# A vision-transformer layer: roots of the norms with scale and offset on ScalarE, and finer waits in the out-projection

### Which function is being tuned?

```python
h = patches @ W.T + b
z = (h - mean(h)) / sqrt(var(h) + 1e-5)          # layer norm
xn = layer_norm(z) * gamma + beta                # a second norm, of z
Q, K, V, gate = xn @ WQ.T + bQ, ..., silu(xn @ Wg.T + bg)   # 16 heads of 64
# per token: state = alpha * state + k v^T ; o = q state
h = h + z + (o * gate) @ WO.T + bO
x3 = (h - mean(h)) / sqrt(var(h) + 1e-5)
combine = top_8_of_32(sigmoid(x3 @ gate_w.T), best 4 of 8 groups)
out = h + sum_e combine_e * down_e(silu(gate_e(x3)) * up_e(x3)) + shared experts
```

### What was edited?

VectorE no longer adds eps before a root: ScalarE takes the root of the variance with eps as its bias, and where two roots are wanted, of the variance times 1 + eps with eps squared as bias, as a second activation. The two constants are set once at the start. Three places of TensorE's order change: the last mixing of values comes after the first eighth of the out-projection; the turn of the projection's output goes half by half, each half after its own copy; and the router's product waits for one rounding copy of two, with the wait for the other moved to the turn of the router's weights, which writes the other bank.

```diff
+        eps, eps_squared = small[:, 184:185], small[:, 185:186]
...
-                if last:
-                    mix_values(STEPS * q + STEPS - 1)
...
             def turn_y(b):
-                pe.wait_ge(s_y_copied, 2 * (b + 1))
                 if b == 0:
                     pe.wait_ge(s_v_copied, STEPS * CH // 2)
                     pe.wait_ge(s_gated, STEPS * CH // 2)
                 else:
                     pe.wait_ge(s_h2_done, 2 * b)
-                turn_tokens(y_ch, s_y_turned)
+                for m in range(KD):
+                    pe.wait_ge(s_y_copied, 2 * b + m + 1)
+                    for g in range(GROUPS):
+                        at = (g % 2) * D + m * P
+                        mm = pe.transpose(bank[2 + g // 2][0:GT, at:at + P],
+                                          y_ch[:, m * BT + g * GT:m * BT + (g + 1) * GT], ident[:, :])
+                mm.then_inc(s_y_turned, 1)
...
             def route(b):
                 pe.wait_ge(s_x3_copied, 2 * (b + 1))
-                pe.wait_ge(s_x3_hi, 2 * (b + 1))
+                pe.wait_ge(s_x3_hi, 2 * b + 1)
...
                 pe.wait_ge(s_comb_done, i + 1)
+                pe.wait_ge(s_x3_hi, 2 * BLOCKS)
...
-            out_project(0)
+            out_project(0, range(1))
+            mix_values(STEPS * CH // 2 - 1)
+            out_project(0, range(1, CH))
...
+            dve.memset(eps, EPS)
+            dve.memset(eps_squared, EPS * EPS)
...
                 ins.then_inc(s_agg, 1)
-                dve.wait_ge(s_agg, b + 1)
-
-
-                dve.tensor_scalar(ve[:, 0:GROUPS], mv[:, :, 1], EPS, None, ALU.add)
-                dve.tensor_scalar(ve[:, GROUPS:2 * GROUPS], mv[:, :, 1], 1.0 + EPS, EPS * EPS,
-                                  ALU.mult, ALU.add).then_inc(s_veps, 1)
...
                 ins.then_inc(s_agg, 1)
-                dve.wait_ge(s_agg, KEPT + 1)
-                dve.tensor_scalar(late_ve[:, 0:LATE], late_mv[:, :, 1], EPS, None, ALU.add)
-                dve.tensor_scalar(late_ve[:, LATE:2 * LATE], late_mv[:, :, 1], 1.0 + EPS, EPS * EPS,
-                                  ALU.mult, ALU.add).then_inc(s_veps, 1)
...
                 ins.then_inc(s_agg2, 1)
-                dve.wait_ge(s_agg2, b + 1)
-                dve.tensor_scalar(ve[:, 0:GROUPS], mv[:, :, 1], EPS, None, ALU.add).then_inc(s_veps2, 1)
...
+            def roots(dst, moments, n, done):
+
+                act.activation(dst[:, 0:n], moments[:, :, 1], ACT.Sqrt, bias=eps[0:GT, :])
+                act.activation(dst[:, n:2 * n], moments[:, :, 1], ACT.Sqrt, bias=eps_squared[0:GT, :],
+                               scale=1.0 + EPS).then_inc(done, 1)
+
             def root(b):
-                act.wait_ge(s_veps, b + 1)
-                act.activation(sd, ve, ACT.Sqrt).then_inc(s_std, 1)
+                act.wait_ge(s_agg, b + 1)
+                roots(sd, mv, GROUPS, s_std)
...
             def late_root():
-                act.wait_ge(s_veps, KEPT + 1)
-                act.activation(late_sd, late_ve, ACT.Sqrt).then_inc(s_std, 1)
+                act.wait_ge(s_agg, KEPT + 1)
+                roots(late_sd, late_mv, LATE, s_std)
...
             def root_2(b):
-                act.wait_ge(s_veps2, b + 1)
-                act.activation(sd[:, 0:GROUPS], ve[:, 0:GROUPS], ACT.Sqrt).then_inc(s_std3, 1)
+                act.wait_ge(s_agg2, b + 1)
+                act.activation(sd[:, 0:GROUPS], mv[:, :, 1], ACT.Sqrt, bias=eps[0:GT, :]).then_inc(s_std3, 1)
```

More of the change, by code:

```diff
@@ L258, in build @@
         mv = small[0:GT, 24:24 + GROUPS * 2].rearrange("p (g n) -> p g n", g=GROUPS)
-        ve = small[0:GT, 32:32 + 2 * GROUPS]
         sd = small[0:GT, 40:40 + 2 * GROUPS]
@@ L270, in late @@
             return small[0:GT, at:at + n]
+        eps, eps_squared = small[:, 184:185], small[:, 185:186]
         late_stat = [stat, late(72, 6 * GROUPS).rearrange("p (g n) -> p g n", g=GROUPS)]
         late_mv = late(96, 2 * LATE).rearrange("p (g n) -> p g n", g=LATE)
-        late_ve, late_sd = late(112, 2 * LATE), late(128, 2 * LATE)
+        late_sd = late(128, 2 * LATE)
         late_inv = late(144, 2 * LATE)
@@ L383, in build @@
         s_agg = sem("agg")
-        s_veps = sem("veps")
         s_std = sem("std")
@@ L390, in build @@
         s_agg2 = sem("agg2")
-        s_veps2 = sem("veps2")
         s_std3 = sem("std3")
```

### Where does the old version spend its time?

One profiled execution on the slowest core, in us unless ns is written; L12 is line 12 of the kernel. 1 busy time (PEld: TensorE's weight loads), 2 busy tenths in 40 slices (PEclk: granted clock), 3 DMA queues, 4 the chain that ended last, 5 costly groups with the idle time before them and its releaser, 6 DMA issues.

```text
span 742.8 us, 17368 instructions
## 1 busy us (share of the span) xinstructions
PE 728.4 (98%) x5786; PEld 711.4 (96%) x5786; DVE 552.4 (74%) x1375; ACT 368.8 (50%) x783; POOL 371.6 (50%) x375
## 2 busy tenths in 40 slices
PE   8899999999999999999999999999999999999998
PEld 7789999999999998999999999999999999999997
DVE  7986778777777773389978677686867768677786
ACT  6676222122222224876656564655656465565643
POOL 5719999935737418767733334333333333333332
PEclk9999999999999999999999999999999999999999
DMA  7401665525133301001255443444434444354323
GB/s 277 177 1 59 208 220 193 185 108 192 62 113 122 136 2 43 1 2 38 76 189 182 162 145 104 148 171 163 131 110 166 164 164 119 116 178 164 123 67 108
DMA packets 43729, 94.49 MB, mean 127 GB/s; under 512 B 4640, under 2 KB 22176, under 8 KB 43680
## 3 DMA queue, kind: packets, MB, share of 16 engines
q1 hardware_dynamic: 43248, 93.06, 36.1%
q10 hardware_dynamic: 432, 0.79, 0.3%
HBM read 75.25 MB, written 18.58 MB: 126 GB/s over the span
## 4 chain that ended last, share of the span: by engine, by line
PE 92%; DVE 3%; DMA 2%; ACT 1%; issue 1%; POOL 0%; ACTq 0%; SPq 0%; DVEq 0%
PE bank L554 16%; PE bank L556 15%; PE bank L555 15%; PE bank L926 11%; PE bank L928 11%; PE bank L927 11%; PE bank L671 4%; PE bank L701 3%; PE bank L676 3%; PE bank L658 2%; DMA weights_raw<-in_w_qkvg 1%; PE bank L595 1%; DMA gated_heads<-in_w_tok 1%; PE bank L587 1%; DVE work L1354 1%
## 5 line engine op out<-in xcount | busy, mean ns | idle before, releaser
L2007 POOL TENSOR_TENSOR gated_heads<-gated_heads,weights_tok_out 128x392 f32<-128x392 f32 x128 | 129.8, 1036 | 239.7 <-ACT gated_heads L1788 199.7
L1381 DVE TENSOR_TENSOR token_store<-bank,token_store 128x392 f32<-128x392 f32 x134 | 69.1, 557 | 83.7 <-PE bank L556 83.7
L1788 ACT ACTIVATE gated_heads<-bank 128x392 f32<-128x392 f32 x128 | 61.0, 511 | 102.6 <-PE bank L928 101.7
L554 PE MATMUL bank<-moving_parts,weights_tok_out 128*128 128x392 f32 x240 | 83.4, 348 | 3.1 <-POOL moving_parts L1856 1.7
L1595 ACT ACTIVATE work<-bank,small 128x392 f32<-128x392 f32 x32 | 18.9, 590 | 118.9 <-DVE gated_heads L1225 118.4
L554 PE MATMUL bank<-xn_hi,weights_even 128*128 128x392 f32 x160 | 57.8, 362 | 0.0
L555 PE MATMUL bank<-xn_hi,weights_even 128*128 128x392 f32 x160 | 54.5, 341 | 0.0
L556 PE MATMUL bank<-xn_lo,weights_even 128*128 128x392 f32 x160 | 54.3, 339 | 0.0
L1754 ACT ACTIVATE bank<-bank 128x392 f32<-128x392 f32 x64 | 29.7, 482 | 43.9 <-PE bank L928 43.5
L554 PEld LDWEIGHTS bank<-moving_parts,weights_tok_out 128*128 128x128 f32 x240 | 45.1, 188 | 4.8 <-issue 4.7
L556 PE MATMUL bank<-moving_parts,weights_even 128*128 128x392 f32 x144 | 49.2, 341 | 0.0
(11 more groups left out here) (241 smaller groups left out, 2353.5 us busy)
## 6 DMA issues: line engine op xcount, KB each, us to landing
weights_tok_out<-comb_dram SPq DMA_DIRECT2D x128, 196.0 KB, 3.5
weights_raw<-in_w_ffn SPq DMA_DIRECT2D x17, 768.0 KB, 6.1
weights_raw<-in_w_qkvg SPq DMA_DIRECT2D x8, 512.0 KB, 4.7
sum_in_even<-in_w_ffn SPq DMA_DIRECT2D x8, 512.0 KB, 4.5
weights_raw<-in_w_ffn SPq DMA_DIRECT2D x8, 512.0 KB, 4.4
operand_sums<-sum_in_even SPq DMA_DIRECT2D x8, 512.0 KB, 2.6
operand_sums<-sum_out_even SPq DMA_DIRECT2D x8, 512.0 KB, 2.6
operand_sums<-weights_raw SPq DMA_DIRECT2D x8, 512.0 KB, 4.1
```

The source lines that it names most:

```text
L554: pe.matmul(dst, wl, xh, start=first, stop=False)
L1381: ins = dve.tensor_tensor(acc(b, m), bank[first_bank + m][:, 0:BT], acc(b, m), ALU.add)
L1788: act.activation(silu_g[t][e], bank[e if t == 0 else 2 + e][:, 0:BT], ACT.Silu).then_inc(s_silu_done, 1)
L2007: pool.tensor_tensor(weighted[t][e], silu_g[t][e], comb[t][:, e * BT:(e + 1) * BT], ALU.mult).then_inc(s_weighted_done, 1)
```

### How fast was the old version?

| | |
|---|---|
| median of 3 runs | 745.69 us (744.2 to 747.12) |
| profiled execution | 745.05 us, span 742.8 us |
| TensorE matmul busy | 728.4 us, 98% |
| VectorE busy | 552.4 us, 74% |
| ScalarE busy | 368.8 us, 50% |
| GpSimd busy | 371.6 us, 50% |
| chain that ended last | TensorE 92%, VectorE 3%, DMA 2%, ScalarE 1% |
| TensorE's wait for VectorE in the last norm (L595 for L1354) | 0.2 us |

### What was expected?

TensorE, busy 98% of the span, was taken to set the time. Shorter waits of 0.8 + 0.7 + 0.5 + 0.45 + 0.3 = 2.75 us, off 745.7, gave 742.9 us, between 741.2 and 744.9.

### Faster or slower?

New time over old: 0.9973, so close to no change.

| | before | after |
|---|---|---|
| median of 20 runs each, same chip | 746.81 us (744.01 to 748.45) | 744.49 us (742.51 to 746.0) |
| ratio after to before | | 0.9973, interval 0.9963 to 0.9983 |
| profiled execution, span | 745.05 us, 742.8 us | 745.24 us, 743.0 us |
| TensorE matmul busy | 728.4 us | 730.4 us |
| VectorE busy, instructions | 552.4 us, 1375 | 549.8 us, 1367 |

The ratio is a gain of 0.27%, 2.0 us of 746.81 (1.3 to 2.8). About half of the executions of either kernel took some 2 us longer than the rest (after: ten at a granted clock of 0.997 or 0.998, median 745.4 us, and ten at 1.0, median 743.4 us; before: eleven with a median of 747.14 us and nine with 745.04 us), so that like against like the gain is 1.6 to 1.8 us. The profiled execution after is no shorter than that of before, because its start is 1.84 us later.

A forecast was written before the change was run, and what follows sets the result against it.

The forecast's parts named there:

- Input norm: TensorE's 1.1 us wait for the second input norm: without VectorE's two additions before ScalarE's root, about 0.8 us goes.
- Last mixing: TensorE's 0.7 us wait before the last mixing of values: six out-projection products now run there, so all 0.7 us goes.
- first turn: TensorE's 0.7 us wait before the projection output's first turn: half its eight transposes run after the first copy, worth 0.5 us.
- Router's wait: TensorE's 0.8 us wait before a router product: waiting for one rounding copy instead of two removes about 0.45 us.
- Late norm and last norm: The changed roots in these two norms together: perhaps 0.3 us gained.
- it carries to the end because what follows is TensorE's own work: From the shortened waits to the run's end: the whole 2.75 us gain is kept.
- The feared turn to the other side: Where the experts begin: ScalarE and GpSimd out of step, new waits of some 7 us, 750 us; chance of slower 0.04.

### Why the prediction came near, and which step failed

The forecast was a gain of 2.75 us from shorter waits of TensorE, carried whole to the end. The measured gain is 2.0 us (1.3 to 2.8), ratio 0.9973; between the same places of the two traces it is 1.64 us. **The main cause of the gain is the changed order of TensorE in the out-projection:** the last mixing of values behind the first eighth of it, and the turn of its output half by half. With the three finer waits alone the kernel ran at 0.9977 of the time before (interval 0.9965 to 0.9988), and the third of them, the router's, added nothing at the end (below); with the changed roots alone it ran at 1.0 (0.9989 to 1.0012). In executions with a granted clock of 0.999 or more the waits alone gained 1.5 us and the roots alone 0.65 us (medians 744.02 and 744.85 us against 745.50 us), the traces' stretches 1.45 and 0.36 us.

- **Input norm, 0.8 us forecast: right at its place.** From the second turn of the tokens to the turn of the second block's normed tokens TensorE took 5.50 instead of 6.24 us, 0.74 us less. Not all of it need be the roots': with the old roots and the finer waits the stretch took 6.03 us, so their part is 0.5 to 0.7 us. ScalarE's two roots, 0.30 and 0.28 us and overlapping, take the place of two additions on VectorE, one of them 0.91 us long, and a root of 0.21 us. The Trainium skill ("ScalarE: Activation LUTs", section "What ACT_TABLE_LOAD costs") says that each per-partition operand adds about 93 ns to an activation; the trace agrees, the root of the last norm (98x4) taking 0.30 us with eps as its bias and 0.20 us without.
- **Last mixing 0.7 us and first turn 0.5 us: right.** From 277.02 us in the profile before (278.15 after), where the last scores begin, to the first turn of normed tokens (296.41 and 296.36) the stretch went from 19.39 to 18.21 us, 1.18 us less.
- **A gain that was not forecast.** The turns of blocks 1 and 2 got shorter too, each 0.88 instead of 1.08 us. The stretch to the second router product lost 1.55 us in all, 0.37 more than those two waits. TensorE's own list shows only its matmuls' waits; the weight loads for these transposes had a list of their own, 1.6 us in four places before and 0.5 us in one after, and the prediction did not read it.
- **Router's wait, 0.45 us: about right at its place, worth nothing at the end.** With that wait alone put back, TensorE waited 0.4 us longer before the router product and 0.4 us less at the last turn of normed tokens; from the second turn of the tokens to the end it was 710.81 us, against 710.84 with the whole change.
- **Late norm and last norm, 0.3 us: wrong, 0.** The long loop with the late norm before it did not get shorter, and the last norm's stretch is the same with the new roots and without them: 18.16 us in both kernels with the finer waits, 17.86 and 17.84 us in the two without.
- **The step that failed is "it carries to the end because what follows is TensorE's own work".** It does not hold for the last norm. There VectorE runs router and norm almost without a rest, beside GpSimd, and TensorE waits for its last instruction: 0.23 us before, 0.95 us after. The stretch from the second router product to the last turn grew from 17.84 to 18.16 us while TensorE came earlier. Two collisions with GpSimd set the length of VectorE's chain. One copy of the router took 1.09 us instead of 0.29, having begun 0.07 us after a subtraction of GpSimd instead of 0.14 us before it; the finer waits alone bring this with them (1.10 us), the new roots alone do not (0.29 us). And what VectorE saves by the missing addition (0.64 us long before) it loses by waiting for GpSimd in the four last normalisations: they took 2.22 us after and 1.59 us with the finer waits alone, 2.90 us with the new roots alone and 2.31 us before. With four of GpSimd's subtractions moved away they took 1.38 us, and TensorE's matmuls no longer waited. The Trainium skill ("SBUF — State Buffer", section "Who interferes with whom") says that GpSimd shares its pair of ports with VectorE, and that of a VectorE instruction in a two-port mode and a GpSimd one whoever issues first holds the pair for its whole length while the other blocks. The trace agrees in the length: after, the copy and the first normalisation (1.25 us, the last one 0.41) each ended 0.15 us after a GpSimd subtraction of 1.01 or 1.02 us beside it. It does not show which of the two issued first in the case of the normalisation, which began 0.08 us before that subtraction while the one ahead of it still ran, nor in which mode VectorE worked.
- **A loss that was not forecast: 0.3 us near the end.** ScalarE stood idle 1.67 instead of 1.39 us before its last rounding copies in every kernel with the new roots. Three idle copies put into the kernel with the waits alone, in the places where the new roots add an instruction, made the same 1.67 us (one execution). So the roots pay 0.5 to 0.7 us in the input norm and cost 0.3 us at the end.
- **The sum came near in part by luck.** Of the 2.75 us, 2.0 us were forecast for the input norm, the last mixing and the first turn, and 1.92 came. The other 0.75 us (router, late norm and last norm) came to nothing. A gain of 0.37 us and two losses of 0.32 and 0.33 us, none of them forecast, make up the rest of the 1.64 us. The forecast time, 742.9 us, also started from 745.7 us before, where the kernel before took 746.81 us beside the result.

The feared turn to the other side, 7 us of new waits where the experts begin, did not come; the new wait is 0.7 us longer than the old one and stands in the last norm.

Why the finer waits shift GpSimd and VectorE against each other by just that much, at the router's copy, was not tried; only that they are shifted is read from the timelines.

### What carries over to other kernels?

A wait that is taken off the busiest engine pays only up to the next place where that engine waits for another's chain; look for that place, and for what its chain shares with a third engine, before adding up the waits. Where VectorE and GpSimd run side by side, an instruction moved or removed on either can change the length of others: here an addition of 0.64 us less made the normalisations behind it 0.59 us longer. Moving the collision away can bring it back elsewhere: with four subtractions of GpSimd put later, 0.83 us was won in the last norm, and waits of 1.2 and 0.2 us came in its place. Read the weight loads' waits beside the matmuls'.

### What did the hardware show that was not expected?

- Three useless instructions in ScalarE's program, hundreds of microseconds earlier, lengthened its idle time before the last copies from 1.38 to 1.67 us. Why was not tried.
- In the profiled execution after, TensorE stood still for 2.39 us at 20.9 us (1.69 us before), waiting for GpSimd, which waited for the first weights. Then, from 24.05 to 27.5 us, its matmuls came every 0.33 us instead of 0.18: the lower of its two clock levels, 1.2 GHz, with a granted clock of 0.51 in that stretch. In the kernel with the waits alone TensorE's wait there was 2.5 us, and its granted clock between 24 and 28 us was 1.00, so the length of the standstill alone did not decide it. The two kernels have the same TensorE program there.
- In the kernel after, three of the router's two-input operations on 98x64 numbers took 0.22 to 0.23 us in its first pass, where GpSimd stood still (324.62 to 324.90 us), and 1.01 to 1.07 us in its second (347.94 to 350.92 us), beside subtractions of GpSimd of 1.03 to 1.04 us.
